# A graph network's last edge pass: beta of the normalised rows read from PSUM, and the idle products removed

**Trace summary.** The page is one execution under the profiler, slowest core; times in us unless marked ns, Lnnn a source line. Parts: engine busy times, 40 slices in busy tenths (PEclk is TensorE's granted clock), DMA queues, the critical chain, the costliest instruction groups (busy, mean ns, idle before and its releaser), DMA issues. The chain is left out here.

```text
span 2119.2 us, 51041 instructions
## 1 busy us (share of the span) xinstructions
PE 1676.8 (79%) x14678; PEld 1204.0 (57%) x14678; DVE 1693.2 (80%) x6232; ACT 1236.9 (58%) x1892; POOL 1460.4 (69%) x1416
## 2 busy tenths in 40 slices
PE   0798888878888888566878887888878877788796
PEld 0565555555565555444656555656656655565574
DVE  2698998957899898447888888888888888888646
ACT  0398998947899898243545545545545445555413
POOL 3177777745777777557777777777777777777325
PEclk9899999977999999677889889888888888989878
DMA  3100101001000100134444444444444444444201
GB/s 103 17 14 13 15 14 16 15 12 22 13 14 14 16 14 14 48 109 127 126 121 125 127 122 125 127 121 125 125 125 125 122 125 127 125 125 126 57 16 46
DMA packets 121937, 157.43 MB, mean 74 GB/s; under 512 B 58986, under 2 KB 95039, under 8 KB 121761
## 3 DMA queue, kind: packets, MB, share of 16 engines
q0 software_dynamic: 53504, 124.22, 22.9%
q1 hardware_dynamic: 66132, 27.83, 4.9%
q10 hardware_dynamic: 2124, 3.22, 0.6%
HBM read 143.09 MB, written 12.06 MB: 73 GB/s over the span
## 5 line engine op out<-in xcount | busy, mean ns | idle before, releaser
L648 POOL DMA_INDIRECT rows<-tab_x,idx x784 | 784.3, 1000 | 265.5 <-issue 231.5
L866 ACT CAST counts<-banks 128x600 bf16<-128x600 f32 x1080 | 629.5, 704 | 75.3 <-PE banks L835 71.9
L835 PE MATMUL banks<-comp_hot,lo_hot 128*128 128x300 bf16 x2160 | 463.3, 300 | 81.0 <-DVE comp_hot L875 62.7
L875 DVE TENSOR_SCALAR comp_hot<-wide,comp 128x600 bf16<-128x600 f16 x1080 | 399.7, 370 | 0.6
L1258 PE MATMUL banks<-WQ,eaT 32*128 32x289 f32 x1568 | 233.4, 497 | 197.1 <-DVE s L1348 195.7
L1348 DVE TENSOR_TENSOR s<-rows,banks 128x578 f32<-128x578 f32 x392 | 280.2, 753 | 119.2 <-DMA rows<-tab_x,idx 92.3
L648 POOL DMA_INDIRECT rows<-tab_p,idx x248 | 279.4, 1126 | 120.8 <-issue 75.3
L1362 DVE SCALAR_TENSOR_TENSOR hid<-s,rstd,be1b 128x256 f32<-128x256 f32 x784 | 340.9, 476 | 0.0
L648 POOL DMA_INDIRECT rows<-tab_h,idx x248 | 281.1, 1133 | 81.3 <-issue 75.3
L1314 ACT ACTIVATE hid<-hid 128x1024 f32<-128x1024 f32 x196 | 207.2, 1057 | 177.9 <-DVE hid L1362 177.9
L874 DVE TENSOR_SCALAR lo_hot<-iota,lo 128x128 bf16<-128x128 bf16 x1080 | 280.4, 260 | 14.2 <-issue 5.3
(11 more groups left out here) (253 smaller groups left out, 1735.9 us busy)
## 6 DMA issues: line engine op xcount, KB each, us to landing
ebuf<-in_edge_attr SPq DMA_DIRECT2D x98, 128.0 KB
rows<-tab_x,idx POOLq DMA_INDIRECT x784
tab_x<-n_tab SPq DMA_DIRECT2D x12, 578.0 KB, 3.9
rows<-tab_p,idx POOLq DMA_INDIRECT x248, 2.5
rows<-tab_h,idx POOLq DMA_INDIRECT x248, 2.5
out<-n_y SPq DMA_DIRECT2D x12, 256.0 KB, 2.3
idx<-in_src SPq DMA_DIRECT2D x160, 4.0 KB
tab_p<-table SPq DMA_DIRECT2D x3, 256.0 KB, 3.2
```

Source lines behind the costliest of these rows:

```text
L648: nc.gpsimd.indirect_dma_start(out=rows[u][:, j, :], out_offset=None, in_=table[:, :], in_offset=bass.IndirectOffsetOnAxis(ap=idx[u][:, j: ...
L835: last = nc.tensor.matmul(Z[slot][:, b * 512:b * 512 + HB], lo_hot[oh][:], comp_hot[oh][:, b * HB:(b + 1) * HB], start=True, stop=True)
L866: nc.scalar.copy(to.rearrange("p (b a) w -> p b a w", b=2), of.rearrange("p b (a w) -> p b a w", w=W)).then_inc(f_act, 1)
L875: nc.vector.tensor_scalar(comp_hot[slot][:], wide[:], comp[:, bass.ds(n, 1)], None, ALU.is_equal).then_inc(f_oh, 1)
```

**Starting point.**

| | us |
|---|---|
| median of 3 runs | 2116.0 |
| lowest, highest | 2110.97, 2120.14 |
| profiled execution, its own time | 2121.25 |
| its span in the profile | 2119.2 |
| GpSimd busy | 1460.4 (69%) |
| VectorE busy | 1693.2 (80%) |
| TensorE busy (products) | 1676.8 (79%) |
| ScalarE busy | 1236.9 (58%) |
| mean granted TensorE clock, share of full | 0.883 |

**Reference program.**

```python
row, col = (edge_index[0], edge_index[1])
msg_in = jnp.concatenate([x[row], edge_attr], axis=-1)
h = msg_in @ W1 + b1
h = jax.nn.gelu(_layernorm(h, g1, be1), approximate=False)
msg = h @ W2 + b2
agg = jax.ops.segment_sum(msg, col, num_segments=x.shape[0])
u = jnp.concatenate([x, agg], axis=-1) @ Wu + bu
u = jax.nn.gelu(_layernorm(u, gu, beu), approximate=False)
return u + x
```

**Patch.** Before the pass VectorE copies `be1b` to bank 7 once and waits for the copy. The scaling of the rows reads its second tensor from there. The six idle products, which wrote that bank, are gone. A semaphore for the copy is added, and cleared with the others of the pass.

```diff
+        s_beta = sem("a_beta")
         of_pass = [*s_idx, s_hot, *s_sum, *s_add, *s_ea, s_eaT, s_eaTsb, s_q, s_s, *s_var, s_std,
-                   s_norm, s_act, s_c, s_rec]
+                   s_norm, s_act, s_c, s_rec, s_beta]
...
-            QB, TB, AB = range(4), 4, (5, 6)
-            FILL, some_iotas = 6, iota[:, :].unsqueeze(1).broadcast_to((P, 4, WIN))
+            QB, TB, AB, BETA = range(4), 4, (5, 6), 7
...
                     for j in range(G):
-                        if j == G // 2:
-                            for _ in range(FILL):
-                                nc.tensor.matmul(banks[7][:], iota[:], some_iotas, start=True, stop=True)
-
...
                         last = nc.vector.scalar_tensor_tensor(out=hid[u][:, j, :], in0=s[u][:, j, 1:1 + H1],
-                                                              scalar=rstd[:, j:j + 1], in1=be1b[:], op0=ALU.mult,
+                                                              scalar=rstd[:, j:j + 1], in1=banks[BETA][:, 0:H1], op0=ALU.mult,
                                                               op1=ALU.add)
...
                 @block.vector
                 def _(v):
+                    nc.vector.tensor_copy(banks[BETA][:, 0:H1], be1b[:]).then_inc(s_beta, 1)
+                    v.wait_ge(s_beta, 1)
```

**After the run.** Run time went down by 1.2%.

| | us |
|---|---|
| changed kernel, median of 4 runs | 2092.18 (2083.86 to 2094.67) |
| kernel before beside it, median of 4 runs | 2118.07 (2110.97 to 2131.88) |
| ratio, 95% interval | 0.9877 (0.9835 to 0.9919) |
| span of the profiled execution | 2082.0 |

What follows compares the result with a forecast made beforehand. The prediction took GpSimd's gathers to bound the last edge pass: 2116 us, minus 33 for gathers no longer held up, plus 8 for TensorE's lower clock, gives 2091 us, range 2074 to 2128.

Steps and rivals of the forecast that it cites:

- 33 gained: Last edge pass: one or two held gathers a group shortened by 0.23 us each, 20 to 44 us over 98 groups, 33 taken.
- 8 given back: Without idle products TensorE's clock drops more, lengthening products and sums; about a quarter of the gain, 8 us, is lost.
- What bounds the pass: Last edge pass: GpSimd's gathers set the pitch, 1.327 us each with a 0.30 us gap, 10.6 us a group.
- The main cause: Gathers begun during VectorE's row scaling wait for their index behind its two SBUF reads: 1.19 us against 0.96 undisturbed.
- The other side: Low clock makes the products-and-sums loop set the pitch, 11.1 us a group, about 2165 us; slower by over 0.5%: 0.14.

**Why the prediction was right.**

The forecast was 2091 us, 33 gained and 8 given back; measured were 2092 us.

- **What bounds the pass.** Right. I said that GpSimd's gathers set the pitch, each with a fixed gap of 0.30 us behind it. In all versions GpSimd's busy time and gaps fill the stretch of 600 us inside the pass. Making VectorE's scaling 118 ns shorter by leaving beta out made the kernel no faster than the changed one (pass 1011.7 against 1007.1 us, one run).
- **The main cause.** Right, and shown: a gather that begins while VectorE scales rows from two SBUF tensors is held up until the scaling is nearly over. Before the change 142 such gathers in 600 us had a mean of 1.072 us and 59 were above 1.1; with beta in PSUM 143 had 0.953 and none was. Over the whole kernel GpSimd's time in the 784 gathers of the pass fell from 784.3 to 755.6 us, 28.7 less, and the pass got 27.6 us shorter, which is the measured gain (25.9 between medians). Beta in PSUM with the idle products kept gave a pass of 1010.8 us in place of 1034.7; the idle products removed with beta in SBUF gave 1030.7 and no gain in time. With half the scalings reading beta from SBUF the pass was 1022.5, about halfway, and in that execution gathers begun in those scalings took 1.091 us, in the others 0.953.
- **How far the reading of it holds.** I put the hold down to the gather's index waiting behind an operation that reads two SBUF tensors. The condition is too narrow. With a scaling that reads one tensor from SBUF and no beta, gathers that began in it were held by the same rule (time left plus 0.82 to 0.86 us), only less, because it ends sooner (0.36 against 0.48 us). What frees the gathers in the changed kernel is that one tensor comes from PSUM: 0 of 179 were held, as with the additions from PSUM in the kernel before (0 of 168 begun with as much left). That it is the index which waits is my reading; no run separates that from another access to SBUF by GpSimd.
- **What the Trainium skill says of it.** The page "SBUF — State Buffer", section "Who interferes with whom", states that a VectorE instruction with two SBUF inputs contends with a GpSimd instruction that reads SBUF, and one with at most one SBUF input, outside the two-port modes, doesn't. These runs agree for two inputs (1.072 us) and for one from SBUF with one from PSUM (0.953). Whether the one-tensor scaling (0.995 us) and the one-hots (0.986 us) ran in a two-port mode no row shows. The same section takes it as inferred that operations of two tensors don't stall the generation of descriptors. For indirect gathers this kernel shows that they are held, behind `prod<-s,ebuf` too (1.077 us): 0.12 us on average, up to about 0.35 us.
- **The size.** I took 0.23 us for each of one or two gathers in a group, 33 us in all. It was 28.7: only about one gather in a group was above 1.1 us (59 in the 57 groups of the stretch), and others were held for less. The guess of how many are hit was a little high.
- **What is given back.** I took off 8 us because a lower clock lengthens products and sums. The clock did fall (0.86 to 0.83 of full in the stretch), but the 8 us were too many in the pass: with and without idle products it was equal, 1007.7 and 1008.1 us on one chip. There VectorE waited 12.8 us longer for the sums in 600, and 16.9 us less for gathered rows. The two errors, 4 us too much gain and up to 8 too much loss, nearly cancelled; that the sum was off by 1 us is partly luck.
- **The other side.** I gave a chance to the case that the loop of products, sums, addition and next rows takes over at 11.1 us a group, for 2165 us. It did not come: GpSimd still waited for VectorE's additions only 6.7 us in 600. With the idle products removed and beta in SBUF the ratio was 1.0063 (1.0009 to 1.0118), while with beta in PSUM the kernels without and with them came out 2 us apart. Whether their absence costs a few us outside the pass stays open.

**What to carry to other kernels.**

Where GpSimd's gathers set the pitch, look at the longest of them, not at the mean, and at what VectorE does as they start: here an operation with two SBUF tensors, or a scaling of one, held them up until it was nearly over, although moving its second tensor to PSUM made it hardly shorter itself (476 to 472 ns). A constant that such an operation reads can live in a PSUM bank. Then compare the slack of the loop that the change makes slower with the cost, before subtracting that cost: here VectorE's wait for gathered rows shrank by more than its wait for sums grew. The changed kernel has some 8 us of such holds left over its 784 gathers, about half of them behind the one-hots and half behind `prod<-s,ebuf`.

**What the runs showed that I had not expected.**

The start of the kernel has two lengths, long before the pass that was changed. The first product of the counts stage (L794 or L795) in two kernels of the same chip, with idle products removed (beta in SBUF) and with every second scaling from SBUF:

```profile
L794 PE MATMUL bank<-table,counts x5292: 183/183/248, 120.2 to 857.2; 128*128 128x49 bf16 x196
```
```profile
L795 PE MATMUL bank<-table,counts x5292: 183/183/248, 105.7 to 844.6; 128*128 128x49 bf16 x196
```

It started at 105 to 106 us in five profiles and at 120 to 121 us in three. TensorE's granted clock makes the difference. Here are the same two kernels from 75 to 90 us (TensorE busy, matmuls, granted clock, DMA share, GB/s):

```profile
75.00:90.00 15.00, 15.00 (x75) 0.50 0.12 19
```
```profile
75.00:90.00 15.00, 15.00 (x141) 1.00 0.12 19
```

In the first TensorE was busy from 75 to 105 us without a break, and the clock stayed at 0.50, the lower of its two levels, 1.2 GHz; in the second it was at 1.00, 2.4 GHz. The median product of L562, which runs there, takes 401 ns in the first and 276 ns in the second. Why the clock did not rise is not shown. The 15 us are more than half of the whole gain, and a reason to measure such a change by the length of its own pass as well as by the total. Both profiles of the changed kernel had the short start, both of the one with beta in PSUM and idle products kept the long one, so it may go with the kernel and not with the execution; then their total times are not a clean measure of the idle products. One-hots also stretch gathers a little: those that began inside one had a mean of 0.99 us, against 0.95 with VectorE idle.
